# First head's queries placed by ScalarE, query products behind the second key score, attention's low part on VectorE

### Which function is being tuned?

```python
xn = _layernorm(x)
# attention
q = (xn @ Wq.T).reshape(b, t, 8, 64)
kv_latent = xn @ Wkv_down.T
k, v = kv_latent @ Wk_up.T, kv_latent @ Wv_up.T      # 8 heads each
attn = softmax(einsum('bqhd,bkhd->bhqk', q, k) * 64 ** -0.5)
a = einsum('bhqk,bkhd->bqhd', attn, v).reshape(b, t, 512) @ Wo.T
# feed-forward; fq(x): scale = max|x| / 6 per block of 16, nearest FP4 value times scale
h = silu(fq(xn) @ fq(w_gate).T) * (fq(xn) @ fq(w_up).T)
out = x + a + fq(h) @ fq(w_down).T
```

### What does the change do?

ScalarE writes the first head's high part straight from m1 into both halves of q_hi, ahead of qp_hi; only the second head's high part still goes by DMA. TensorE makes the query products after the second key score of the slot, no longer after the first, and ScalarE's second exponential stands ahead of the query copies. on_lo moves from GpSimd to VectorE, ahead of qp_lo in VectorE's program, and GpSimd takes the reciprocal root of a chunk's variance (chunk_rstd) ahead of the hidden chunk's rounding, where on_lo stood.

```diff
 # sync: place_query
-                for v in range(2):
-                    sp.dma_start(q_hi[v * R:(v + 1) * R, h, :].bitcast(F32), qp_hi[u * R:(u + 1) * R, :].bitcast(F32)).then_inc(q_hi_placed[u], 16)
+                if u:
+                    for v in range(2):
+                        sp.dma_start(q_hi[v * R:(v + 1) * R, h, :].bitcast(F32), qp_hi[R:P, :].bitcast(F32)).then_inc(q_hi_placed, 16)
 # gpsimd: slot
-                m = split_pair(t)
-                if m is not None:
-                    pool.wait_ge(on_hi_done, m.n(1, 1))
-                    pool.tensor_tensor(on_lo[:, m.c % PAIRS, :], on[:, :], on_hi[:, m.c % PAIRS, :].bitcast(F32),
-                                       ALU.subtract).then_inc(on_lo_done, 1)
+                n = norm_chunk(t)
+                if n is not None:
+                    chunk_rstd(n)
...
                 n = norm_chunk(t)
-                if n is not None:
-                    chunk_rstd(n)
 # scalar: queries_high
+                h = 2 * m.c % QH
+                if m.over(2).any():
+                    act.wait_ge(st_psum, m.n(2 * CH, -3 * CH))
+                for v in range(2):
+                    act.activation(q_hi[v * R:(v + 1) * R, h, :], m1[0:R, :], ACT.Copy).then_inc(q_hi_first, 1)
                 if m.any():
-                    for u in range(2):
-                        act.wait_ge(q_hi_placed[u], m.n(2 * 16))
+                    act.wait_ge(q_hi_placed, m.n(2 * 16))
                 act.activation(qp_hi[:, :], m1[:, :], ACT.Copy).then_inc(q_hi_done, 1)
 # scalar: slot
                 exp(0)
+                exp(1)
                 m = q_pair(t)
                 if m is not None:
                     queries_high(m)
-                exp(1)
                 exp(2)
 # vector: slot, behind the hidden chunk's scales
+                m = split_pair(t)
+                if m is not None:
+                    dve.wait_ge(on_hi_done, m.n(1, 1))
+                    dve.tensor_tensor(on_lo[:, m.c % PAIRS, :], on[:, :], on_hi[:, m.c % PAIRS, :].bitcast(F32),
+                                      ALU.subtract).then_inc(on_lo_done, 1)
                 m = q_pair(t)
                 if m is not None:
                     queries_low(m)
 # tensor: query_scores
-                        pe.wait_ge(q_hi_placed[u.c % 2], m.n(2 * 16, 2 * 16))
+                        if u.c % 2:
+                            pe.wait_ge(q_hi_placed, m.n(2 * 16, 2 * 16))
+                        else:
+                            pe.wait_ge(q_hi_first, m.n(2, 2))
 # tensor: slot
                 key_scores(t, 0)
+                key_scores(t, 1)
                 if q_pair(t) is not None:
...
                 m = q_pair(t)
                 if m is not None:
                     queries(m)
-                key_scores(t, 1)
                 d = down_chunk(t)
```

More of the change, by code:

```diff
@@ L232, in transformer_layer @@
         q_lo_done = sem("q_lo_done")
-        q_hi_placed = [sem(f"q_hi_placed{b}") for b in range(2)]
+        q_hi_placed = sem("q_hi_placed")
+        q_hi_first = sem("q_hi_first")
         q_lo_placed = [sem(f"q_lo_placed{b}") for b in range(2)]
```

### What does the profiler show before the change?

The page is one execution under the profiler, slowest core; times in us unless marked ns, Lnnn a source line. Parts: engine busy times, 40 slices in busy tenths (PEclk is TensorE's granted clock), DMA queues, the critical chain, the costliest instruction groups (busy, mean ns, idle before and its releaser), DMA issues.

```text
span 1444.8 us, 25618 instructions
## 1 busy us (share of the span) xinstructions
PE 1370.7 (95%) x7908; PEld 1024.7 (71%) x7908; DVE 1095.9 (76%) x2415; ACT 735.5 (51%) x1613; POOL 1205.8 (83%) x1302
## 2 busy tenths in 40 slices
PE   3689999999999999999999999999999999999996
PEld 3457677777777777776867777786776777776775
DVE  8878778787877878787787877878777787866651
ACT  3555555454545545455554545555455554545441
POOL 6788888888888889889888888988888888877783
PEclk8899999999999999999999999999999999999998
DMA  4222132222223222312322222222221322222120
GB/s 129 55 63 71 45 85 74 56 75 78 59 64 85 69 62 70 82 50 74 84 57 70 75 64 67 71 70 61 78 78 47 84 75 57 66 71 63 49 61 29
DMA packets 90727, 98.35 MB, mean 68 GB/s; under 512 B 30177, under 2 KB 57313, under 8 KB 90593
## 3 DMA queue, kind: packets, MB, share of 16 engines
q1 hardware_dynamic: 90592, 96.72, 25.6%
HBM read 37.16 MB, written 8.65 MB: 32 GB/s over the span
## 4 chain that ended last, share of the span: by engine, by line
PE 51%; POOL 34%; DVE 7%; issue 5%; SPq 1%; DMA 1%; ACT 1%; POOLq 0%; DVEq 0%; ACTq 0%
PE m L1100 24%; POOL key_sum L583 16%; PE po L1312 8%; PE st L1277 5%; PE mx L1248 5%; PE st L1278 4%; POOL h_norm L602 3%; POOL h_norm L600 3%; POOL hq L508 3%; PE m L1326 2%; DVE xn L918 2%; POOL h_norm L508 2%; POOL on_lo L593 2%; POOL x_norm L555 1%; PE m L1262 1%
## 5 line engine op out<-in xcount | busy, mean ns | idle before, releaser
L856 DVE TENSOR_REDUCE row_max<-mx 128x1 f32<-128x512 f32 x512 | 327.1, 680 | 108.7 <-PE mx L1248 108.1
L733 ACT ACTIVATE probs<-st 128x512 f32<-128x512 f32 x512 | 284.2, 594 | 154.3 <-PE st L1278 154.3
L583 POOL TENSOR_TENSOR key_sum<-key_sum,probs 128x512 f32<-128x512 f32 x256 | 329.2, 1286 | 36.7
L1312 PE MATMUL po<-probs,lat_tok 128*64 128x512 f32 x1024 | 233.8, 598 | 0.0
L1277 PE MATMUL st<-q_hi,lat 128*128 128x512 f32 x512 | 217.2, 424 | 0.6 <-ACT probs L733 0.5
L1278 PE MATMUL st<-q_lo,lat 65*128 65x512 f32 x512 | 203.0, 396 | 0.0
L1248 PE MATMUL mx<-lat,q_hi 128*128 128x512 f32 x512 | 173.4, 416 | 9.8 <-DVE wgu_lo L850 4.4
L1100 PE MATMUL m<-wgu_hi,xt_hi 128*128 128x352 f32 x512 | 168.7, 329 | 7.3 <-DVE lat_tok L951 5.0
L1100 PE MATMUL m<-wgu_lo,xt_hi 128*128 128x352 f32 x512 | 166.0, 324 | 0.0
L1100 PE MATMUL m<-wgu_hi,xt_lo 128*128 128x352 f32 x512 | 165.8, 324 | 0.0
L583 POOL TENSOR_TENSOR key_sum<-probs 128x512 f32<-128x512 f32 x128 | 164.2, 1283 | 0.0
(11 more groups left out here) (179 smaller groups left out, 3251.8 us busy)
## 6 DMA issues: line engine op xcount, KB each, us to landing
q_hi<-qp_hi SPq DMA_DIRECT2D x256, 128.0 KB, 2.3
q_lo<-qp_lo SPq DMA_DIRECT2D x128, 128.0 KB, 2.4
inv_b<-inv_rows SPq DMA_DIRECT2D x128, 128.0 KB, 2.9
x_in<-in_L_attn_x_dram SPq DMA_DIRECT2D x64, 128.0 KB, 2.3
acc<-in_L_attn_x_dram SPq DMA_DIRECT2D x64, 128.0 KB, 2.2
out_dram<-acc SPq DMA_DIRECT2D x32, 256.0 KB, 2.5
q_lo<-neg_max SPq DMA_DIRECT2D x128, 2.0 KB
den_spread<-den SPq DMA_DIRECT2D x64, 4.0 KB
```

The lines of the kernel that those rows point to most:

```text
L583: pool.tensor_tensor(total, first, last, ALU.add).then_inc(sum_step, 1)
L733: act.activation(probs[:, t.c % 2, kc, :], st[kc % 2][:, :], ACT.Exp).then_inc(exp_done, 1)
L856: dve.tensor_reduce(row_max[:, u.c % 2, qc:qc + 1], mx[qc % 2][:, :], AX.X, ALU.max).then_inc(mx_taken, 1)
L1312: last = pe.matmul(po[v * R:(v + 1) * R, :], lat_tok[:, s.c % 2, kc, 0:R], probs[:, v, kc, :], start=(kc == 0), stop=(kc == CH - 1))
```

### How fast was the old version?

| | |
|---|---|
| measured, median of 3 | 1445.04 us |
| profiled execution, its own time | 1446.56 us |
| its span | 1444.8 us |
| TensorE matmul busy | 1370.7 us (95%) |
| GpSimd busy | 1205.8 us (83%) |
| VectorE busy | 1095.9 us (76%) |
| ScalarE busy | 735.5 us (51%) |
| TensorE busy, 350 to 520 us | 167.12 of 170 us |
| VectorE and ScalarE busy, 350 to 520 us | 133.49 and 88.81 us |
| on_lo on GpSimd | 64 of 1277 ns |
| DMAs q_hi<-qp_hi | 256 of 128 KB, 2.3 us to landing |

### What was predicted before the run?

TensorE was taken to bound the steady loop. A loss of 29 us less gains of about 14 made it 15 us slower: 1460 us, 8 times in 10 between 1434 and 1482.

### What happened to the run time?

The edit cost 1.2% of the run time.

The changed kernel takes 1462.39 us (median of 4, 1461.12 to 1464.73) against 1445.95 us for the kernel before, run beside it: ratio 1.0115, 95% interval 1.0097 to 1.0134. The profiled execution spans 1460.6 us.

The account below looks back on a forecast made before the run.

Parts of the forecast that it names:

- The delay of qp_hi: ScalarE, every second slot: second exponential and two 64x512 copies ahead of qp_hi make it come about 1.4 us later.
- The cover: VectorE, same slots: some 0.5 us of qp_hi's lateness hides in a wait before the accumulation.
- The stall: TensorE, next slot's first products wait for banks the late row maxima free: 0.6 us in some 48 slots, 29 us.
- The gains: TensorE's shortened waits for hid, the query DMA, key_sum and lat_tok: together some 15 us, 20 at best; 14 in the net.
- the first head's share of the DMA wait: Row-maximum products wait 9.4 us for the query DMA, on the weight loads; the first head loses this wait.
- the wait of the query products for hid: TensorE waits 9.4 us in 14 places for VectorE's hid; the second key score fills half, some 6 us.
- GpSimd's relief: GpSimd loses 64 subtractions and takes its reciprocal root earlier: 5 to 8 us off the waits for key_sum and lat_tok.
- The low part on VectorE: Attention's low part falls in the other slots, where VectorE waited 1.7 us for TensorE before row_max, so it should fit.
- The way to the other side: ScalarE's queue runs earlier with GpSimd relieved, row_max hides behind key scores, no new stall: 1430 us; chance of faster 0.27.

### Why the prediction had the side and the size, and where its terms were off

The main cause of the slowdown is the order of VectorE's program behind a late qp_hi. In the odd slots ScalarE now does the second exponential and two 64x512 copies ahead of qp_hi; VectorE's qp_lo waits for that, and the slot's last two row maxima stand behind qp_lo. They free the banks that the next slot's first row-maximum products take, and TensorE, which bounds the loop, waits for them 48 times (26.6 us on the matmuls alone, 1.3 us before the change). Taking qp_lo behind the row maxima, with every other part of the change in place, turned 1462.39 into 1429.90 us; taking the copies out and putting the exponential back gave 1427.07 us. This is the loss that the prediction named, with its path and its 48 slots.

- **The delay of qp_hi** was put at 1.4 us, three operations 0.47 us apart. It was 1.69 us. The two exponentials did take 0.96 us from the start of the first to the first copy, but the two copies took 1.21 us, about 0.6 us each: they do not overlap the operation behind them as the exponentials do. Why, no run shows.
- **The cover**, the part of that delay that hides in VectorE's wait before its accumulation, was put at 0.5 us. In one such slot, read before and after the change, qp_hi came 1.69 us later and the row maxima 1.09 us later against the last key score, so 0.60 us was hidden.
- **The stall** was put at 0.6 us net in each of the 48 slots, 29 us. TensorE lost 0.88 us in that slot, which in 48 slots would be 42 us, and undoing the copies and the exponential's place together gave back 35.3 us. That is a net figure, as without the copies the weight loads wait for the query DMA again, 12.7 us over the run. So this term was too small, by 6 us or more.
- **The gains** were put at 14 us (15 in another place), 20 at best. The kernel without copies and with the exponential back stands 19.5 us below the one before, and has not even the first head's share of the DMA wait that the forecast counted in. So this term was too small as well, by 5 us or more. Two errors of like size cancelled: 35.3 - 19.5 = 15.8 us, against 16.4 measured and 15 forecast. That 1460 us came so near to 1462.39 is partly luck.
- **What the gains were made of**: the wait of the query products for hid was to be filled by half, some 6 us (14 times 0.46 us is 6.4 us, two thirds of 9.4 us). In the changed kernel it vanished whole, and it vanished too with on_lo back on GpSimd and the reciprocal root back in its old place. With the copies alone in the kernel before it fell to 4.4 us. No run had the later query products alone, so their own share is not shown. GpSimd's relief was put at 5 to 8 us; with on_lo and the reciprocal root put back the kernel took 6.1 us more, so that size held.
- **The low part on VectorE fits** its slot, as forecast: it holds nobody in the loop, though it takes 1126 ns there and not the 690 ns of its neighbours.
- **The parts of the delay do not cost in proportion.** The copies alone, put into the kernel before, cost 3.1 us net: they used up the 0.56 us by which the row maxima led the last key score, but waits for the query DMA and for hid went with them. With the query products later and on_lo on VectorE, the same copies cost 13.3 us (1440.33 against 1427.07 us). The exponential's place, on top of the copies, cost another 22.1 us (1462.39 against 1440.33 us): once the lead is gone, each further 0.1 us is paid in every one of the 48 slots. The exponential's place without the copies was not run. What was expected of the copies alone, 1460 us at least, left out what they give back, and came out 10 us or more too high.
- **The way to the other side**, that ScalarE's queue would run early enough, did not come about: ScalarE runs from one operation into the next in these slots, and with GpSimd relieved its first exponential starts 3.21 us ahead of the last key score, against 3.22 us before.

### What carries over to other kernels?

An engine that is busy half the time can still set the pace, when an in-order neighbour stands behind its last result with work that somebody else needs sooner: before lengthening a queue, look at what stands behind the consumer's wait in the consumer's own program. Lateness costs little while there is lead and its full length afterwards, so an addition that is cheap by itself can be dear together with another; read the lead from the timeline (here 0.56 us from row_max to the last key score) and set the whole sum against it. Where the wait cannot be shortened, the order can be changed: the same work took 32.5 us less with one operation moved behind the two that TensorE was waiting for.

### What was not expected of the hardware?

The low part of attention takes VectorE 1126 ns in the mean (628 at the shortest), and GpSimd's operations beside it grow: hq takes 833 ns in the mean, against 788 with the subtraction on GpSimd. The timeline of the changed kernel shows how:

```profile
713.68 0.85 POOL L601 TENSOR_TENSOR h_norm<-h_norm,h_magic 128x352 f32<-128x352 f32 x1
...
713.90 1.18 DVE L986 TENSOR_TENSOR on_lo<-on,on_hi 128x512 fp32r<-128x512 f32 x1
714.61 1.11 POOL L510 TENSOR_TENSOR hq<-h_norm,h_small 128x352 f32<-128x352 f32 x1
```

The subtraction is recorded from 713.90 us, but GpSimd's h_norm lasts until 714.53 us; from there to its end at 715.08 us are 0.55 us, a little less than its shortest time. GpSimd's next operation, recorded from 714.61 us, takes 1.11 us where it took 0.79. The two engines take turns here; the subtraction has both its inputs in SBUF, and so have GpSimd's operations. That fits what the Trainium skill states in SBUF — State Buffer, section "SBUF: two separate sides": a pair of ports is shared by VectorE and GpSimd and is held exclusively for a whole instruction, so that the other one blocks. So a subtraction of 1277 ns left GpSimd and came back there in part as waiting. Over the whole kernel GpSimd is busy 57.3 us less than with the subtraction and the reciprocal root put back (1149.4 against 1206.7 us), while the 64 subtractions took it 81.4 us there; some 24 us came back. VectorE gained only 18.2 us (1105.0 against 1086.8 us) by a subtraction that takes it 72.1 us, as operations of its own got shorter: the first scaling of a hidden chunk takes 544 ns in the mean, against 698, and xn 413 ns, against 738. That the turns for the ports make all of this difference is not shown.
